# Softmax of the self stage by one exponential a unit, and three experts' weights split ahead in that stage

## The diff under test

Self stage, softmax: VectorE now subtracts the maximum from the whole unit (128 x 512, from PSUM to SBUF), ScalarE makes one exponential of the 128 x 512 unit in place, and VectorE adds up the eight sums before the reciprocal. The PSUM bank of the scores is free after the subtraction.

Self stage, weights: in each pair of tiles but the last, a third of an expert at a time is loaded, split by GpSimd in the steps that follow (high part, then low part), and both parts are stored to a new tensor in HBM, for the experts 7, 10 and 13. The buffers are those in which the output weights used to be loaded early; three of these four are now loaded in the first steps of the last pair of tiles, after the stores out of the same buffers.

Expert stage: for these three experts GpSimd issues two loads straight into the slot's halves, and splits twelve others as before. The whole experts are taken one place earlier in the order (7 between 5 and 6), and are reported ready with the split expert that follows them. Clearing blocks for the sorted rows is now done wholly in the cross stage, in three writes a tile. Some small tensors share space, and the cross stage's semaphores are cleared and used again.

```diff
...
 
 TURNS, SPLITS = len(turn_counts(True)), sum(w[1] != "R" for w in turn_counts(True))
 FIRST = 4
+FILLS = 3
 
 
 def build_cross(nc, ctx, sem, t, keep):
...
         sp.dma_start(XT[:], x_d[0]).then_inc(xt_in, 16)
 
         def iteration(i, first, last):
+            if not (first or last):
+                fill(FILLS * i - FILLS)
             if not last:
-                fill(2 * i)
                 for j in range(2):
                     load_kv(2 * i + 2 + j)
             for j in range(2):
...
                 if j == 0 and not first:
                     sp.wait_ge(x1_made, i + 1)
                     sp.dma_start(XT[:], x_d[i]).then_inc(xt_in, 16)
-            if not last:
-                fill(2 * i + 1)
+                if not (first or last):
+                    fill(FILLS * i - FILLS + 1 + j)
 
         tiles(sp, iteration)
         sp.wait_ge(rope_done, B + 1)
...
     a_first = keep["early_all"][:, 0:HQ // 4 * P].rearrange("p (h x) -> p h x", x=P)
     raw = keep["early"] + keep["early"] + keep["ahead"][:1]
     tab = sb("rope_s_tab", [P, 2, 3, DH // 2])
-    wo_raw = keep["ahead"] + [sb("wo_last", [P, KC, BANK])[:]]
+    wo_raw = [sb("wo_first", [P, KC, BANK])[:]] + keep["ahead"]
+    sets = [a.rearrange("p k x -> p (k x)") for a in keep["ahead"]]
+    p_raw, p_high = ([a[:, j * PIECE:(j + 1) * PIECE] for a in sets] for j in range(2))
+    p_in, p_out = keep["pre_in"], keep["pre_out"]
+    pre_seen, pre_hi, pre_lo = sem("pre_seen"), sem("pre_hi"), sem("pre_lo")
     WO = [Shared(ws, c * WSZ, (KC, D)) for c in range(HQ // 2 // KC)]
     AS = Shared(ws, AT_A, (HQ // 4, P))
     wo_hi, wo_lo = sem("wo_hi"), sem("wo_lo")
...
             return not last or v + k < GI
         return GI * i + v, 2 * i + v // HKV, v % HKV, ahead
 
+    def has_group(v, last):
+        return not last and v >= HKV
+
+    def has_before(i, v):
+        return v < HKV and not (isinstance(i, int) and i == 0)
+
     def turns(eng, step):
 
         for v in range(GI):
...
         sp.dma_start(tab[:], t["rope_s"]).then_inc(tab_in, 16)
         sp.dma_start(mask_f[:], t["mask"]).then_inc(tab_in, 16)
         sp.dma_start(raw[4], t["w_qkv"][4]).then_inc(w_in[4], 16)
+        for done in keep["cleared_later"]:
+            sp.sem_clear(done)
+
         def step(i, v, last):
             u, tt, g, ahead = plan(i, v, last)
-            if isinstance(u, int) and u in WO_STEPS:
-                c = WO_STEPS.index(u)
-                if c == 0:
-                    sp.wait_ge(w_ready, WCH)
+            pre_moves(i, v, last)
+            if last and v in WO_STEPS:
+                c = WO_STEPS.index(v)
+                if c:
+                    sp.wait_ge(p_out[c - 1], 32 * NPRE)
                 sp.dma_start(wo_raw[c], t["w_o"][:, c * KC:(c + 1) * KC, :]).then_inc(wo_in[c], 16)
             if last and v == 2:
                 for j in range(2):
...
                              t["h2T"][tt + 2]).then_inc(ht_in[v // HKV], 16)
             if not (isinstance(u, int) and u == 0):
                 store(u - 1, tt if g else tt - 1, (g - 1) % HKV, (v - 1) % 2)
-            if g == 2 and not last and not isinstance(i, int):
-                r = 2 * NT - 4 + 2 * i + v // HKV
-                sp.dma_start(t["xs_r"][r], t["zeros"]).then_inc(keep["fill_in"], 16)
+
+        def pre_moves(i, v, last):
+            g = v % HKV
+            if g < PIECES and has_before(i, v):
+                m = i - 1
+                sp.wait_ge(pre_lo, PIECES * m + g + 1)
+                for part, src in enumerate((p_high[g], p_raw[g])):
+                    sp.dma_start(t["w_pre"][m, part, g], src).then_inc(p_out[g], 16)
+            if g >= 1 and has_group(v, last):
+                m = i
+                if isinstance(i, int):
+                    if v == HKV + 1:
+                        sp.wait_ge(w_ready, WCH)
+                else:
+                    sp.wait_ge(p_out[g - 1], 32 * m)
+                sp.dma_start(p_raw[g - 1], t["w_exp"][PRE_STEP * m + PRE_FIRST + 1, :, (g - 1) * PIECE:g * PIECE]).then_inc(
+                    p_in[g - 1], 16)
 
         def store(u, tt, g, j):
             sp.wait_ge(ao_made, u + 1)
...
                 if g == 1:
                     rope_k(tt + 1)
                 rope_q(u + 3, tt + (g + 3) // HKV, (g + 3) % HKV)
+            if g == 3 and has_group(v, last):
+                pre_low(i, 0)
+            if g < 2 and has_before(i, v):
+                pre_low(i - 1, g + 1)
             if ahead(1):
                 norm(u + 1, (v + 1) % 2)
+            if g >= 2 and has_group(v, last):
+                pre_high(i, g - 2)
+            if g == 0 and has_before(i, v):
+                pre_high(i - 1, 2)
             if last and v in WO_SPLIT:
                 wo_high(WO_SPLIT.index(v))
             if last and v == GI - 2:
                 pool.wait_ge(q_mm, NGRP)
                 pool.wait_ge(keep["a_in"][0], 16)
                 pool.tensor_copy(AS.hi, a_first).then_inc(wo_hi, 1)
+
+        def pre_high(m, j):
+            pool.wait_ge(p_in[j], 16 * m + 16)
+            pool.sem_inc(pre_seen, 1)
+            pool.tensor_copy(p_high[j].bitcast(F32R), p_raw[j]).then_inc(pre_hi, 1)
+
+        def pre_low(m, j):
+            pool.wait_ge(pre_hi, PIECES * m + j + 1)
+            pool.tensor_tensor(p_raw[j].bitcast(F32R), p_raw[j], p_high[j], ALU.subtract).then_inc(pre_lo, 1)
 
         def wo_high(c):
             pool.wait_ge(kv_mm, NT)
...
                     act.copy(to, src[a * DH:(a + 1) * DH, :, b, :]).then_inc(t_out, 1)
 
         def exps(u, j):
-            act.wait_ge(max_made, u + 1)
-            for h in range(REP):
-                act.activation(PR[j][:, h, :], psS[j][:, h, :], ACT.Exp, bias=nmax[j][:, h:h + 1],
-                               accum_out=rsum[j][:, h:h + 1]).then_inc(exp_done, 1)
+            act.wait_ge(max_made, 2 * u + 2)
+            act.activation(PR[j][:], PR[j][:], ACT.Exp).then_inc(exp_done, 1)
 
         def v_high(tt, dst):
             act.wait_ge(k_terms, 3 * tt + 3)
...
         def maxes(u, j):
             dve.wait_ge(s_mm, u + 1)
             dve.tensor_reduce(nmax[j][:], psS[j][:], AX.X, ALU.max, negate=True).then_inc(max_made, 1)
+            dve.wait_ge(max_made, 2 * u + 1)
+            dve.tensor_tensor(PR[j][:], psS[j][:], nmax[j][:].unsqueeze(2).to_broadcast([P, REP, S]),
+                              ALU.add).then_inc(max_made, 1)
 
         def recips(u, j):
-            dve.wait_ge(exp_done, REP * (u + 1))
+            dve.wait_ge(exp_done, u + 1)
+            dve.tensor_reduce(rsum[j][:], PR[j][:], AX.X, ALU.add).then_inc(recip_made, 1)
+            dve.wait_ge(recip_made, 2 * u + 1)
             dve.reciprocal(rinv[j][:], rsum[j][:]).then_inc(recip_made, 1)
 
         def v_low(tt, dst):
...
 
         def scores_mask(u, tt, g, j):
             pe.wait_ge(t_out, 4 * order_q(tt, g) + 4)
-            wait(pe, exp_done, REP * (u - 1))
+            wait(pe, max_made, 2 * (u - 1))
             pe.matmul(psS[j][:], ident_r, mask, start=True, stop=False, skip_group_check=True)
 
         def scores(g, j, kt, heads):
...
 NTILE = NT * TOPK + NE - 1
 DUMMY = 2 * NT
 NBLK = NE * NT + DUMMY
-assert NBLK // NT == 2 * NT - 2 + 2 * (NT // 2 - 2)
+assert NBLK // NT == FILLS * (NT - 2)
 XR, YR, HR = 4, 3, 3
 SORT_AT = 8
 ON_WAY = 3
+WHOLE = tuple(PRE_FIRST + PRE_STEP * m for m in range(NPRE))
+SPLIT = tuple(e for e in range(1, NE) if e not in WHOLE)
+ORDER = sorted(range(NE), key=lambda e: e + 1.5 * (e in WHOLE))
+TAKEN = sorted(range(1, NE), key=lambda e: e - 1.5 * (e in WHOLE))
+READY = [max(ORDER.index(a) for a in range(e + 1)) for e in range(NE)]
+assert WHOLE[-1] < NE - 1 and PIECES * PIECE == 2 * KC * I + NIT * D
 
 C_BIAS, C_TRI, C_TRIG, C_DIAG = 0, NE, NE + NE * NE, NE + NE * NE + NG * NG
 C_K = C_DIAG + GS * GS
...
     tri_g = (np.arange(NG)[None, :] < np.arange(NG)[:, None]).astype(np.float32)
     slot = np.arange(NE) % NSLOT
     step = np.where(np.arange(NE) == NE - 1, 0, np.where(slot == NSLOT - 1, 1 - NSLOT, 1)) * SLOT
-    real = (np.arange(NE) < NE - 1).astype(np.float32)
+    real = np.append(np.diff(READY), 0).astype(np.float32)
     parts = [bias, tri.ravel(), tri_g.ravel(), -1e30 * np.eye(GS).ravel(), np.arange(TOPK), np.arange(NE) * T,
              np.arange(NT) * P - (np.arange(NT) == 0), step, real]
     return np.concatenate([np.asarray(p, np.float32) for p in parts]).reshape(1, C_END)
...
     scattered, slot_free = [sem(f"scattered{j}") for j in range(HR)], sem("slot_free")
     cols_made, row_mm, table_made = sem("cols_made"), sem("row_mm"), sem("table_made")
     sh_hi, sh_lo, e0_hi, e0_lo = sem("sh_hi"), sem("sh_lo"), sem("e0_hi"), sem("e0_lo")
-    pool_hi, w_ready = sem("pool_hi"), sem("w_ready")
+    pool_hi, w_ready, whole_in = sem("pool_hi"), sem("w_ready"), sem("whole_in")
     a_mm, silu_made, prod_made, hid_hi, hid_lo = (
         sem(n) for n in ("a_mm", "silu_made", "prod_made", "hid_hi", "hid_lo"))
```

(85 more changed lines are left out.)

## The program it belongs to

```python
def _L0_attn_ref(hidden_states, w_qkv, w_o):        # the self stage: 32 heads, 4 key heads, sequences of 64
    ...
    scores = jnp.einsum('bqhd,bkhd->bhqk', q, k) * D ** (-0.5)
    causal = jnp.tril(jnp.ones((s, s), dtype=bool))
    scores = jnp.where(causal[None, None], scores, jnp.finfo(scores.dtype).min)
    attn = jax.nn.softmax(scores, axis=-1)
    out = jnp.einsum('bhqk,bkhd->bqhd', attn, v).reshape(b, s, HQ * D)
    return jnp.einsum('bso,ho->bsh', out, w_o)
...
        def body(acc, inp):                          # the expert stage: 16 experts, 4 a token
            g, u, d, we = inp
            y = jax.nn.silu(x @ g.T) * (x @ u.T) @ d.T
            return (acc + we[:, None] * y, None)
...
    x = x + _L0_xattn_ref(_layernorm(x, axis=-1), ctx_512, ...)
    x = x + _L0_attn_ref(_layernorm(x, axis=-1), L0_attn_w_qkv, L0_attn_w_o)
    x = x + _L0_ffn_ref(_layernorm(x, axis=-1), L0_ffn_gate_weight, L0_ffn_expert_bias, ...)
    return x
```

## The kernel as it stood

| what | value |
|---|---|
| time, median of three runs | 1446.62 us |
| profiled execution: own time, span | 1441.12 us, 1439.3 us |
| busy over the span: TensorE, VectorE, ScalarE, GpSimd | 93%, 55%, 51%, 38% |
| 860 to 900 us (self stage): busy of TensorE, VectorE, ScalarE, GpSimd | 39.40, 19.60, 30.11, 14.14 us of 40 |
| 980 to 1020 us (end of the self stage): TensorE busy, granted clock | 30.44 us of 40, 0.83 |
| 1300 to 1420 us: TensorE's waits for GpSimd's splits | 2.4 us, once |
| 1350 to 1360 us: TensorE busy, granted clock | 9.23 us of 10, 0.83 |
| 1380 to 1420 us: busy of TensorE, GpSimd | 28.22, 27.07 us of 40 |
| last matmul | begins at 1411.10 us, takes 0.40 us |
| the 32 multiplications of the probabilities (GpSimd), begin | 785.0 to 1008.3 us, 1.04 us each |
| a split on GpSimd, 128 x 2048 copy / 128 x 3072 difference | 1.89 / 6.81 us |

### One profiled run, no edit

How to read it: one execution, slowest core, us unless ns; L and a number is a source line. 1 busy time by engine, 2 the same in 40 slices (tenths; PEclk the granted TensorE clock), 3 DMA queues, 4 the chain that set the end, 5 groups by cost and what they waited for, 6 DMA issues and landing times. The chain is left out here.

```text
span 1439.3 us, 22817 instructions
## 1 busy us (share of the span) xinstructions
PE 1342.3 (93%) x7136; PEld 1102.6 (77%) x7136; DVE 792.5 (55%) x1388; ACT 728.0 (51%) x1736; POOL 549.5 (38%) x337
## 2 busy tenths in 40 slices
PE   7999899999999999999987999998899989999991
PEld 6777678888887878787866888887788768787771
DVE  5444565756666666666555454445388833433245
ACT  3444565656556565656545777777221223333330
POOL 4421414142323233241103333334034395238975
PEclk9998999999999999999998999999899999999996
DMA  6886350413223241413042334432642166546767
GB/s 241 271 289 194 134 185 21 181 53 140 93 95 124 67 166 46 187 44 117 1 175 76 103 111 140 138 110 96 237 183 102 75 229 202 185 134 213 253 190 227
DMA packets 79128, 209.66 MB, mean 146 GB/s; under 512 B 5904, under 2 KB 39184, under 8 KB 73104
## 3 DMA queue, kind: packets, MB, share of 16 engines
q1 hardware_dynamic: 69616, 163.65, 32.9%
q0 software_dynamic: 7136, 38.80, 8.1%
q10 hardware_dynamic: 2304, 6.29, 1.1%
HBM read 154.46 MB, written 92.01 MB: 171 GB/s over the span
## 5 line engine op out<-in xcount | busy, mean ns | idle before, releaser
L809 DVE TENSOR_TENSOR probsT_lo<-psTr,probsT_hi 128x512 fp32r<-128x512 f32 x256 | 176.6, 690 | 166.0 <-ACT probsT_hi L762 165.6
L762 ACT CAST probsT_hi<-psTr 128x512 fp32r<-128x512 f32 x256 | 149.9, 586 | 197.8 <-PE psTr L896 194.0
L896 PE MATMUL psTr<-ident,probs 128*128 128x128 f32 x1024 | 153.6, 274 | 11.9 <-DVE probsT_lo L809 5.9
L896 PEld LDWEIGHTS psTr<-ident,probs 128*128 128x128 f32 x1024 | 124.2, 141 | 51.3 <-DVE probsT_lo L809 14.5
L804 DVE TENSOR_REDUCE nmax<-psS 128x1 f32<-128x1024 f32 x128 | 155.4, 1214 | 7.7 <-PE psS L81 6.7
L717 ACT ACTIVATE probs<-psS,nmax 128x1024 f32<-128x1024 f32 x128 | 143.6, 1122 | 8.8 <-DVE nmax L804 8.8
L673 POOL TENSOR_TENSOR w_slots<-ctx_f,w_slots 128x512 fp32r<-128x512 f32 x32 | 41.3, 1292 | 279.2 <-ACT w_slots L724 279.2
L79 PE MATMUL psV<-probsT_hi,w_slots 128*128 128x512 f32 x256 | 114.9, 449 | 0.7
L79 PE MATMUL psS<-w_slots 128*128 128x512 f32 x256 | 112.6, 440 | 2.7 <-DVEq L797 2.0
L79 PE MATMUL bank<-w_slots,ao_first_hi 128*128 (+1 forms) x244 | 103.8, 425 | 5.9 <-issue 2.9
L1640 POOL TENSOR_TENSOR w_slots<-w_ahead,w_slots 128x3072 fp32r<-128x3072 f32 x15 | 102.2, 6811 | 1.2
(11 more groups left out here) (300 smaller groups left out, 3266.2 us busy)
## 6 DMA issues: line engine op xcount, KB each, us to landing
w_ahead<-w_exp POOLq DMA_DIRECT2D x14, 1536.0 KB, 7.4
qe<-stage SPq DMA_DIRECT2D x16, 1024.0 KB, 6.9
w_slots<-qe SPq DMA_DIRECT2D x15, 1024.0 KB, 5.1
wraw<-w_pairs SPq DMA_DIRECT2D x7, 1792.0 KB, 11.8
early<-xs SPq DMA_DIRECT2D x47, 256.0 KB, 2.7
xs<-h_rows SPq DMA_DIRECT2D x47, 256.0 KB
early<-ctx SPq DMA_DIRECT2D x16, 512.0 KB, 9.8
ao<-attn_out SPq DMA_DIRECT2D x32, 256.0 KB, 2.9
```

The costliest lines, as they stand in the source:

```text
L762: act.copy(PT[k % PTN].hi[:], psT[slot][:]).then_inc(turned_hi, 1)
L809: dve.tensor_tensor(out, psT[slot][:], f32(hi), ALU.subtract).then_inc(turned_free, 1)
L896: last = pe.transpose(psT[slot][:, q * P:(q + 1) * P], src(q), ident[:])
```

## Expected

The prediction took TensorE as the bound in the self stage, with the bare softmax chain on the path at its end. Its terms, -5 + 3 - 3 - 4.5, made about -10 us: 1437 us, range 1427 to 1449.

## Measured

New time over old: 0.9968, so close to no change.

The changed kernel takes 1441.89 us (median of 20 runs, 1436.18 to 1445.95) against 1446.57 us (median of 20 runs beside it): a ratio of 0.9968, 95% interval 0.9955 to 0.9981, so 4.7 us less. The single runs of either kernel lie within some 8 us of their median, and the two profiled executions happen to differ by only 0.4 us, so these two are compared by stretches, not by their ends.

The account below looks back on a forecast made before the run.

Parts of the forecast that it names:

- No gain in the steady steps of the self stage: Self stage, steady steps: TensorE is the bound, busy 39.4 of 40 us, so ScalarE's saving lies off the path.
- the 70% forecast: Self stage: VectorE rises from about half busy to some 70% and stays clear of the limit.
- The pieces of an expert: Self stage, some steps: GpSimd's third of an expert, 1.4 us copy and 3.4 us difference, nearly no overrun of 7.2 us.
- 5 us off the end of the self stage: End of self stage, softmax chain bare: 2.2 us less a unit against TensorE's three waits of 6.8 us, 5 us off.
- 3 us lost by the late output weights: End of self stage: output weights come late and in a crowd of transfers, giving 3 us back.
- 3 us off in the expert stage: Expert stage: without TensorE's one 2.4 us wait for a split and the lower clock around it, 3 us off.
- 4 to 5 us off by earlier gathers: After the splits: three fewer on GpSimd let gathers begin about 4 us after TensorE, 4 to 5 us off.

## Looking back

### Why the prediction had the direction and not the size

The main cause of the measured 4.7 us (ratio 0.9968, 0.9955 to 0.9981) is in the expert stage, and most of it does not come from the lower number of splits. In the kernel before, a small sorting step of VectorE stood 5.45 us beside a split of GpSimd, and TensorE lost 3.8 us by it; the new order of the experts moved that split away. The kernel before with nothing but its sorting begun two tiles later, which also avoids this, took 0.9971 (0.9958 to 0.9983). The 47 tiles of experts went by in 229.0 us instead of 235.0, and the longer end of the self stage took 3 us of this back: with the three experts split ahead but the old softmax, the kernel took 0.9923 of the time before (0.9895 to 0.9951); with the new softmax alone it took 1.0015 (0.9997 to 1.0032).

- **No gain in the steady steps of the self stage.** Right. TensorE was the bound there; from the first turned probabilities to the last query product it took 203.0 us before and 203.1 after, while ScalarE's share of the kernel fell from 51 to 47%. VectorE was busy for 26.7 us of 40 from 860 to 900 us, 67%, near the 70% forecast. The softmax of a unit shrank from 4.2 to 2.0 us as summed. The pieces of an expert were sized too large for GpSimd, 1.4 and 3.4 us; they took 1.04 and 2.4 us and did not hold the steps.
- **5 us off the end of the self stage.** This is the step that failed, with the wrong sign. The prediction shortened the bare chain by the 2.2 us that a unit's softmax is shorter. But the chain of those steps also went through VectorE, which makes the low part of the output weights there in 2.28 us, hidden beside the exponentials before. The new sum stands behind it in the same queue and adds 0.68 us, and TensorE's turning products took 0.45 us longer after the longer wait, so the multiplications came 6.67 us apart instead of 5.5. TensorE's three waits grew from 6.8 to 9.0 us (7.6 in a second profile), and the end of the stage from 19.3 to 22.4 us. With the new softmax alone the end took 22.0 us, with the weights ahead and the old softmax 19.4 us.
- **3 us lost by the late output weights.** Wrong: with the weights ahead and the old softmax the end of the stage was as long as before to 0.1 us. The two errors at this place together are a forecast of 2 us less and a measurement of 3 us more.
- **3 us off in the expert stage.** Too small, and by another way than argued. The 47 tiles took 6.0 us less. The wait for a split that the prediction wanted to remove is still there, 1.90 us instead of 2.38; the step around it took 6.98 us instead of 8.91, because the wait was 0.5 us shorter and the clock no longer fell there. This needed no fewer splits: with the later sorting alone the same step took 7.15 us. The collision of the sorting step with a split was worth 3.8 us in the steps of the tiles, and some 3.5 us between the medians where it alone was taken out of the kernel before. The prediction did not see the step's 5.45 us at all. With the ready experts taken in their place of the order, the gain was gone entirely (1.0011, 0.9998 to 1.0024), with the collision back and GpSimd waiting twice, 6.96 and 6.4 us, for a whole expert that it had asked for too late.
- **4 to 5 us off by earlier gathers.** Half shown. The splits no longer hold the gathers: after the last one GpSimd waited 4.11 us for landed rows (5.64 us in a second profile). But from the last store of a tile to the end the changed kernel took 22.1 us in one profile and 25.7 in the other, and 24.4, 24.3 and 25.6 us in three other kernels with the experts split ahead, against 25.8 before and 26.9 and 27.6 in the two other kernels that split all experts in this stage: 24.4 against 26.8 us on average. In the first profile the last eight gathers began 3.7 us after the last store, in the second 6.8, before the change 6.4. What holds them there stays open.

The sum, -5 + 3 - 3 - 4.5, was -10 us; what the profiles show is +3 for the end of the self stage, 2 to 4 more between that and the first expert tile, 6 less for the tiles, and 0 to 4 less behind them. The 2 to 4 us (156.3 and 158.2 us against 154.6) were in no term of the sum, and their cause stays open. Another cost was in none either. Where the whole experts are loaded, in two transfers of 1.5 MB each, the DMA engines are full (share 1.00 from 1350 to 1365 us, against 0.69 from 1345 to 1360 before). In three of the kernels with experts split ahead TensorE waited for rows of tiles in the middle of the stage, 4.8, 4.1 and 1.7 us; in the changed kernel's two profiles it did not. How the rest of the gain of the kernel with the weights ahead and the old softmax divides between the tiles and the gathers stays open, as its one profile took 5.6 us more than its median.

On the two collisions the Trainium skill, page "SBUF — State Buffer", section "Who interferes with whom", states that VectorE and GpSimd share a pair of ports, and that "a DVE instruction with two SBUF inputs contends with a GpSimd instruction that reads SBUF": the one that starts first keeps it for its whole length and the other blocks. The traces agree in both directions: a comparison of 128 x 128 with both inputs in SBUF took 5.45 us until GpSimd's difference was over and 0.28 us alone, and a multiplication of GpSimd took 2.98 us behind VectorE's difference of 2.24 us and 1.04 us alone.

### What to carry to other kernels

When work is moved from one engine to another, look at the queue that receives it in every stretch where it is on the path, and not only in the steady one: what stands ahead of it there counts in full. Look in the trace for single instructions of VectorE or GpSimd with two tensors of SBUF as inputs that take many times their usual length. Here they were collisions; one of them was moved by a constant, and that gave 0.9971 where the whole change gave 0.9968 and 0.9938 in its two measurements. And when data is made ready ahead, ask for it early enough in the order of its consumer: with the same three experts fetched one place later, GpSimd waited 6.96 and 6.4 us for them, TensorE 1.9 us, the collision was back, and nothing was gained.

### What the runs showed of the hardware

- VectorE and GpSimd held each other for the rest of a whole instruction where both read two tensors of SBUF: 0.28 us became 5.45 us before the change, 5.37 us with the new softmax alone and 5.70 us with the ready experts in their place of the order, each beside a GpSimd difference of 6.8 us, and GpSimd's 1.04 us became 2.98 us beside a VectorE difference of 2.24 us.
- An instruction of VectorE with one input in PSUM was not held: in the middle of the same GpSimd difference one of 128 x 256 took 0.43 us, as elsewhere (0.42 us).
- A short wait of TensorE can cost more than its length, but need not. After the wait of 2.05 us in the kernel before, the granted clock was 0.81 and then 0.85 in two stretches of 5 us, and 1.00 again in the next; the step from copy to copy took 8.69 us instead of 4.9. After the wait of 2.29 us at the same collision, with the ready experts in their place of the order, the clock stayed at 1.00 and the step took 7.90 us. What decides between the two is not shown. The windows, first of the kernel before, then of that other one:

```profile
1245.00:1250.00 5.00, 2.95 (x10) 2.02 (x9) 3.48 (x5) 0.39 (x2) 2.33 (x2) 0.81 0.49 145
1250.00:1255.00 5.00, 5.00 (x23) 4.04 (x23) 1.50 (x4) 1.92 (x4) 0.00 (x0) 0.85 0.86 324
1255.00:1260.00 5.00, 5.00 (x26) 4.05 (x25) 1.78 (x5) 1.93 (x4) 0.00 (x0) 1.00 0.29 102
```

```profile
1255.00:1260.00 5.00, 2.45 (x9) 1.75 (x10) 3.23 (x5) 0.97 (x2) 2.07 (x2) 1.00 0.57 165
1260.00:1265.00 5.00, 5.00 (x26) 4.01 (x25) 1.73 (x4) 1.93 (x4) 0.00 (x0) 1.00 0.85 305
```
